# GpSimd's three sums of an expert's output tiles: one tile in each of three expert steps, in place of three in one step

**Profiler page.** One profiled execution on the slowest core, in us unless ns is written; L12 is line 12 of the kernel. 1 busy time (PEld: TensorE's weight loads), 2 busy tenths in 40 slices (PEclk: granted clock), 3 DMA queues, 4 the chain that ended last, 5 costly groups with the idle time before them and its releaser, 6 DMA issues. The chain is left out here.

```text
span 1388.4 us, 27487 instructions
## 1 busy us (share of the span) xinstructions
PE 1261.6 (91%) x8572; PEld 906.9 (65%) x8572; DVE 1108.4 (80%) x1975; ACT 1095.4 (79%) x2021; POOL 1077.3 (78%) x1054
## 2 busy tenths in 40 slices
PE   6576658999999998999999999999999999999997
PEld 4233335677767776777677776777677766777775
DVE  3889779997999899998999799989999899920000
ACT  2799948788878887888788887888788888866674
POOL 1276647997989888887899788988888789965555
PEclk9657769999999999999999999999999999999999
DMA  8575524432443334342443244333434244300000
GB/s 263 154 220 160 175 54 119 111 101 57 116 111 98 88 84 116 97 100 71 119 109 93 58 115 112 98 88 81 115 96 100 60 105 110 96 1 12 1 1 12
DMA packets 99000, 134.57 MB, mean 97 GB/s; under 512 B 9700, under 2 KB 96167, under 8 KB 98846
## 3 DMA queue, kind: packets, MB, share of 16 engines
q1 hardware_dynamic: 92286, 122.23, 33.9%
q10 hardware_dynamic: 6560, 10.49, 2.2%
HBM read 128.84 MB, written 3.84 MB: 96 GB/s over the span
## 5 line engine op out<-in xcount | busy, mean ns | idle before, releaser
L617 PE MATMUL O<-w_hi,fa 128*128 128x256 f16 x3072 | 578.2, 273 | 34.8 <-POOL fa L1365 33.9
L1365 POOL TENSOR_TENSOR fa<-fa 128x375 f16<-128x375 f32 x512 | 448.6, 889 | 121.4 <-ACT fa L836 121.3
L1167 DVE TENSOR_TENSOR_SCAN V<-decay,V 128x375 f32<-128x375 f32 x492 | 458.2, 931 | 30.6 <-ACT decay L815 30.0
L834 ACT ACTIVATE fa<-Z,hb_s,zs 128x375 f32<-128x375 f32 x512 | 344.2, 672 | 151.0 <-PE Z L603 150.1
L1353 POOL TENSOR_TENSOR y<-y,hs 128x750 f32<-128x750 f32 x224 | 370.0, 1652 | 83.3 <-DVE hs L1180 83.2
L617 PE MATMUL O<-w_lo,fa 128*128 128x256 f16 x1536 | 419.1, 273 | 0.0
L617 PEld LDWEIGHTS O<-w_hi,fa 128*128 128x128 f16 x3072 | 301.0, 98 | 111.0 <-POOL fa L1365 53.4
L836 ACT ACTIVATE fa<-Z,hb_s,zs 128x375 f16<-128x375 f32 x512 | 344.9, 674 | 2.4 <-PE O L617 2.4
L815 ACT ACTIVATE decay<-dl,chan_s 128x374 f32<-128x374 f32 x512 | 283.9, 614 | 10.9 <-DVE V L1167 6.8
L1156 DVE TENSOR_TENSOR V<-brow,V 128x375 f32<-128x375 f32 x512 | 269.3, 526 | 17.1 <-DMA brow<-bc_kept 17.1
L1180 DVE TENSOR_TENSOR hs<-crow,V 128x375 f32<-128x375 f32 x492 | 262.9, 534 | 3.6 <-DMA crow<-bc_kept 3.3
(11 more groups left out here) (172 smaller groups left out, 1033.5 us busy)
## 6 DMA issues: line engine op xcount, KB each, us to landing
brow<-bc_kept SPq DMA_DIRECT2D x256, 187.5 KB, 3.1
crow<-bc_kept SPq DMA_DIRECT2D x256, 187.5 KB, 3.1
x_tok<-in_x SPq DMA_DIRECT2D x42, 125.0 KB
xu<-in_x_t SPq DMA_DIRECT2D x21, 250.0 KB, 3.5
fa<-in_w ACTq DMA_DIRECT2D x4, 1024.0 KB, 7.5
w_hi<-in_w ACTq DMA_DIRECT2D x3, 1024.0 KB, 7.7
w_lo<-in_w ACTq DMA_DIRECT2D x3, 1024.0 KB, 7.1
out<-fa SPq DMA_DIRECT2D x8, 375.0 KB
```

The lines of the kernel that those rows point to most:

```text
L617: last = mm(O[:, b, cols], hp[hq][:, s % HR, t * P:t * P + 128], w2p[wp][:, e, j, :], start=(j == 0 and n == 0 and t != 1), stop=(j == HJ ...
L834: fn(h32[:, s % HR, :], Z[:, s % ZR, 0:T], ACT.Relu, **args)
L1167: v.tensor_tensor_scan(kept, decay[:, n % DR, h, :], drv[:, h, :], 0.0, ALU.mult, ALU.add).then_inc(S["scan_done"], 1)
L1365: g.tensor_tensor(hp[1][:, s % HR, 0:T], h32[:, s % HR, :], hp[0][:, s % HR, 0:T], ALU.subtract).then_inc(S["lo_done"], 1)
```

**Starting point.**

| | before |
|---|---|
| median of 3 runs | 1392.72 us (1387.93 to 1397.56) |
| the profiled execution | 1390.24 us, span 1388.4 us |
| TensorE (PE) busy | 1261.6 us, 91% of the span |
| VectorE (DVE) busy | 1108.4 us, 80% |
| ScalarE (ACT) busy | 1095.4 us, 79% |
| GpSimd (POOL) busy | 1077.3 us, 78% |
| mean granted TensorE clock | 0.952 |

**Task.**

```
h = relu(layernorm_affine(x.reshape(8, 375, 512)) @ W.T + b)              # tok
h = h + mixer(layernorm(h))          # 32 states: h = h*exp(d*A) + b*u, y += c*h; then @ W_out.T
# experts, x_flat = layernorm(h)
probs = sigmoid(x_flat @ Wg + bg)
weights = probs * (probs > 0.5)
h_e = relu(einsum('td,edh->eth', x_flat, W1) + b1[:, None, :])
expert_out = einsum('eth,ehd->etd', h_e, W2) + b2[:, None, :]
h = h + einsum('te,etd->td', weights, expert_out)                          # (8, 375, 256)
```

**Patch.**

`gather` takes the tiles to be added. It was called once for an expert, in the step with s % 8 == 4, for all three tiles. It is now called for tile 0 in step 4, tile 1 in step 5 and tile 2 in step 6, each time behind that step's `low`. The same holds for the last expert of the phase before. The very last gather of the kernel still takes three tiles at once.

```diff
-            def gather(f, e):
+            def gather(f, e, tiles=range(NT)):
 
-                for t in range(NT):
+                for t in tiles:
                     pool.wait_ge(S["evac_done"], NT * (E * f + e) + t + 2)
                     if e > 0:
                         pool.wait_ge(S["acc_done"], NT * (E * f + e) + t + 1)
...
             def experts(f, s, old):
                 low(f, s)
-                if s == LAG + 1 and old:
-                    gather(f - 1, E - 1)
-                if s % HJ == LAG + 1 and s > HJ:
-                    gather(f, s // HJ - 1)
+                for t in range(NT):
+                    if s == LAG + 1 + t and old:
+                        gather(f - 1, E - 1, (t,))
+                    if s % HJ == LAG + 1 + t and s > HJ:
+                        gather(f, s // HJ - 1, (t,))
```

**After the run.** New time over old: 1.0056, so slower.

| | before | after |
|---|---|---|
| median | 1396.26 us (9 runs, 1387.93 to 1398.04) | 1401.83 us (9 runs, 1398.50 to 1406.42) |
| ratio | | 1.0056, 95% interval 1.0038 to 1.0074 |
| span of the profiled execution | 1388.4 us | 1400.0 us |
| VectorE busy | 1108.4 us | 1119.0 us |
| GpSimd busy | 1077.3 us | 1069.1 us |

The kernel became slower, by about 7.8 us by the ratio (0.0056 x 1396 us); the medians stand 5.6 us apart.

The account below looks back on a forecast made before the run. TensorE was taken to set the pace of the expert phases, its 33.9 us of waits for low parts bounding the gain. 1392.7 - 12 (gain) + 2 (late store) = 1382.7, say 1383 us, 1370 to 1393 in 8 of 10 cases.

Parts of the forecast that it names:

- TensorE's wait for low parts bounds the gain at 33.9 us: Expert phases: TensorE's 39 waits for a low part before the second product, 33.9 us, are all that GpSimd costs there.
- The low parts behind a group of sums come 1.4 and 0.7 us earlier: Two of three sums, 0.70 us each, leave the next low part's way: up to 1.4 us earlier, the one behind 0.7.
- the wait of 0.78 us behind one group vanishes: A wait of 0.78 us that followed a group of three sums and a sum into y should vanish.
- 12 of 20 us were to stay as gain: About 20 of 33.9 us were put down to sums just before; part returns as waits two steps later, 12 kept.
- GpSimd costs nothing but those waits of TensorE: In the expert phases GpSimd costs only the 33.9 us, in 39 waits, of TensorE's second product for a low part.
- has slack at the end of a batch: VectorE has slack at a batch's end, so only 2 of 14 us are charged for the late store.
- The store is late by 2 us in each of seven phases: The last sum ends at about 684.5, behind the store's 682.33; SyncE and row loads wait some 2 us, in seven phases.
- 2 of those 14 us are paid: Of the late store's 14 us over seven phases, 2 us are charged to the time, given VectorE's slack.
- The strongest way to the other side: Late store passes on whole, 7 times 2 us, and GpSimd, being full, gives back all but 8 us: about 1399 us.

**Why the prediction was wrong.**

The forecast was 1383 us, 1370 to 1393, from a median of 1392.7 us of three runs of the kernel before; nine runs gave 1396.3 us for it and 1401.8 us for the changed kernel. So 3.6 us of the miss of 18.8 us is the starting point, and the other 15.3 us lie between a forecast gain of 9.7 us and a loss of 5.6 us between the medians (7.8 us by the ratio).

**The main cause.** The change made three small operations of VectorE, which it does not touch, stand still longer while GpSimd ran. The sum of a token tile with its bias (256 elements a partition, both inputs in SBUF) went from 29.6 to 48.1 us in 24 calls, its longest from 3.75 to 6.12 us; with the relu (17.3 to 10.6 us) and the normalisation (19.0 to 19.7 us) behind it, VectorE lost 12.5 us more to these three in the two traces, which stand 11.6 us apart; 7.3 of these 11.6 us fall in the two phases in which the bias sum of the first tile grew by 5.7 and 4.2 us. VectorE's states came late, GpSimd waited 104.9 us for them in place of 83.2 before its sums into `y`, and the low parts behind those reached TensorE later. With one operand of each of the three in PSUM, so that they took 0.40 to 0.48 us each time (this leaves out the token bias and a division), the spread kernel was no longer slower than the one with all three sums in one step but faster, 1376.3 against 1381.7 us. VectorE was 33 to 46 us lighter there, and its slack could have hidden other losses; with fixed idle sums that made it as busy as in the kernel before, spread was slower again, but by 0.24% and not by 0.56%. An estimate gives the same size: 33.1 us less of VectorE's busy time made the kernel before 1.02% (14 us) faster, 0.43 us for each, so 12.5 us more would cost 5.4 us, or 0.38%.

**The second cause.** The last sum of a batch comes two steps later, and the batch's store stands in SyncE's program order between the row loads of the mixer's states. With VectorE's lost time made the same fixed length in both kernels, spread was still 0.24% slower (ratios 1.0018 and 0.9994 to the kernel before); with the last expert's sums alone put back in one step it was level (0.9990). The two parts do not simply add: in the changed kernel as it is, putting the store's time back moved the ratio only from 1.0056 to 1.0049. The ratios suggest 0.32% of the 0.56% for the stand-still and 0.24% for the store. Each ratio has an interval of 0.15% to 0.18% to either side, so both are barely clear of zero and the share of each stays open; that the first is the larger rests on the traces and on the estimate.

Point by point, the steps of the prediction:

- *TensorE's wait for low parts bounds the gain at 33.9 us.* Spreading the sums gained no more in any pair of runs. But it says nothing of what the change can add, and the wait grew to 42.3 us. Nor is it what GpSimd costs: with VectorE's three operations freed of it the kernel before became 14 us faster while this wait fell by 5.6 us only.
- *The low parts behind a group of sums come 1.4 and 0.7 us earlier, and the wait of 0.78 us behind one group vanishes.* Right for the next low part, and that wait did vanish. 12 of 20 us were to stay as gain. This term failed too. Even with VectorE's three operations freed of GpSimd, spreading the sums gave 5.4 us of time, the late store included, and 3.7 us of TensorE's wait (28.3 to 24.6 us). With VectorE as busy as before and the store at its old time it gave 0.04% (ratios 0.9990 and 0.9994), which is nothing clear of the noise, and 2.1 us of that wait (33.7 to 31.6 us). Why so little stays is not shown; the work of the sums still lies ahead of later low parts.
- *GpSimd costs nothing but those waits of TensorE, and VectorE, whose own time was put at no change, has slack at the end of a batch.* This is the step that failed most: a longer time of VectorE's operations was not in the sum, and it was 12.5 us. The trace of before had the warning: the same sum of 256 elements took 0.41 us in some calls and 3.75 us in others, the long ones with GpSimd's instructions back to back beside them. A group whose longest call is nine times its shortest, on an engine that is 80% busy, belongs in the sum. Moving GpSimd's work moved the places where it gets through. The slack is small beside that: 33 us less of VectorE's work gave 1.02% of the time, and 32 us of idle sums put in its place took 0.96% back.
- *The store is late by 2 us in each of seven phases, and 2 of those 14 us are paid.* The mechanism was right, the sizes were not. In five of six phases with row loads around the store it was late by 0.64 to 0.74 us, in one by 1.7; in the seventh no mixer runs beside it. The price came out near 3.5 us (0.24% to 0.28%) where VectorE's pace was fixed, against the 2 us charged; with intervals of 0.15% or more to either side the two are not clearly apart.
- *The strongest way to the other side, 1399 us by the late store with GpSimd giving back all but 8 us of the gain.* The time was near that, but by another way: stand-still of VectorE was not among the forecast's mechanisms, and the store alone does not make it.

**How the blocking looks in the rows.** In 24 calls of the tile sum the shortest takes 0.41 us, and after the change one lasts 6.12 us, while six GpSimd instructions start beside it, and ends in GpSimd's next gap; the weighing of a state, with one of its two operands in PSUM, takes 0.52 to 0.55 us in all 492 calls. The Trainium skill, page "SBUF — State Buffer", section "Who interferes with whom", says that a VectorE instruction with two SBUF inputs contends with a GpSimd instruction that reads SBUF, and so does one in a 2-port mode, which `tensor_scalar` can enter. By that the relu and the normalisation, with one SBUF tensor each, can contend as well; the trace agrees, with 0.28 to 1.76 us for the same relu. The Trainium skill, page "SBUF — State Buffer", section "🎯 Summary: rules for kernel authors", says that the second one to issue fully blocks until the first finishes. The trace agrees in the calls of 1.12 and 1.53 us, which ended 0.3 to 0.4 us behind the end of one GpSimd instruction, beside the start of the next. It differs in the long ones: there VectorE stayed blocked over several GpSimd instructions that followed each other without a gap, and the measurement decides.

**What to carry to other kernels.**

Before work of GpSimd is moved, look in VectorE's groups for operations with both inputs in SBUF, or short SBUF-to-SBUF ones, whose longest call is many times their shortest: how long they take depends on where they fall among GpSimd's instructions, and a change of its order can change their time. An operand from PSUM took this away here, and made both kernels 1.0% and 1.4% faster than the kernel before, with part of the computation left out. And when a transfer waits in a queue's program order among loads that another engine needs, check how far its last producer may move: here 0.65 us more of the store's wait became 0.69 us more of VectorE's wait at the next row.

**What the runs showed that was not expected.**

- GpSimd's run without a gap can hold VectorE's instruction for the whole run, not for one instruction: 6.12 us over six GpSimd instructions, 4.61 us over a run of 4.3 us from its start. In the calls of 1.12 and 1.53 us VectorE got in between two instructions without a gap, and what makes the difference stays open.
- Which gap it catches goes by leaps. For the first tile of a batch, beside the experts, the bias sum took 0.41 or 3.75 us in the kernel before, 4.6 or 6.12 us in the changed one, and 0.41, 4.6 or 6.10 us with the last expert's sums put back; 1.71 us is the only value between, in the first phase with the sums of its experts 0 to 6 put back.
- A faster neighbour can cost: in the fifth phase TensorE and ScalarE were 0.9 us further along, the next low part stood ready, and so GpSimd had no gap of 0.46 us at that place any more.
